# The tokens' product with W1 as three split products, one token tile at a time

### What is the reference?

```python
# x: (2, 2048, 512); all matrices 512x512; LN = layer norm; 32 routed experts and one shared
def xattn(inputs, context, Wq, Wk, Wv, Wcq, Wck, Wcv, gamma, beta, W1, b1):
    a = attention(inputs, inputs, inputs, Wq, Wk, Wv, causal=True) + inputs
    h = LN(a, gamma, beta)
    c = attention(h, context, context, Wcq, Wck, Wcv, causal=False) + h
    h = LN(c, gamma, beta)
    f = relu(einsum('bse,ed->bsd', h, W1) + b1)
    return relu(LN(f + h, gamma, beta))

x = x + xattn(LN(x), ctx, ...)
x = x + ffn(LN(x), ...)     # softmax gate, 4 of 32 experts a token, plus silu(x@sw1)*(x@sw3)@sw2
```

### What was edited?

W1 is split once, behind the first group's V products (the high part by ScalarE, the rest by VectorE, in place of the raw weight). The second norm's tile is transposed, its high part copied by ScalarE to Ts and the rest subtracted from the same PSUM bank by VectorE (split2a, split2b); only then its product f0 or f1 runs, as three products. The second tile's transpose now follows the first tile's bias add (g0). The rest of x for q and v is laid out tile by tile in the memory of V, each tile of it overwritten by the V tile made from it. A half's first step needs the previous group's xn and no longer its lmax; the norm and the transpose have waits of their own for that. The shared expert's raw weight moves to an x buffer, its first load is issued after group 5's xn, and the first two splits of its weights move from behind the steps s of tile 29 and p of tile 30 to behind s and p of tile 31. The statistics of the next group's x come one and a half tiles earlier.

```diff
-        k["xs"] = tuple(at(f"xs_{part}", kb, [P, C, GN], F32R) for part, kb in (("hi", 80), ("lo", 100)))
+        k["xs"] = at("xs_hi", 80, [P, C, GN], F32R), at("xs_lo", 108, [P, QT, C, P], F32R)
+        k["Ts"] = at("Ts", 32, [P, 2, 2, C, P], F32R)
+        k["W1_raw"], k["W1_lo"] = at("W1_raw", 100, [P, C, D]), at("W1_lo", 100, [P, C, D], F32R)
...
-                              raw=at("sw_raw", 100, [P, C, D]),
+                              raw=at("sw_raw", 16, [P, C, D]),
...
-    ("turn2b", "pe", 0.45, 0.7), ("f0", "pe", 3.43, 0), ("g0", "dve", 1.5, 0), ("f1", "pe", 3.43, 0),
-    ("g1", "dve", 1.5, 0), ("stats3", "dve", 1.7, 1.6), ("norm3a", "dve", 1.5, 0), ("norm3b", "dve", 1.5, 0),
+    ("split2a", "dve", 0.75, 0), ("f0", "pe", 2.75, 0), ("g0", "dve", 1.5, 0), ("turn2b", "pe", 0.45, 0.7),
+    ("split2b", "dve", 0.75, 0), ("f1", "pe", 2.75, 0), ("g1", "dve", 1.5, 0), ("stats3", "dve", 1.7, 1.6), ...
...
             if g:
-                needs.append(("lmax", g - 1, h))
+                needs.append(("xn", g - 1, h))
...
+        if name == "norm1a" and g:
+            needs.append(("turn3b", g - 1, h))
+        if name == "turn1a" and g:
+            needs.append(("lmax", g - 1, h))
...
-    x_stats_at = {("s", (s - 1) * GT + 2, groups_of[(s - 1) * GT + 2] - 1): s for s in range(1, B * G)}
+    x_stats_at = {("p", (s - 1) * GT + 1, groups_of[(s - 1) * GT + 1] - 1): s for s in range(1, B * G)}
...
-    shared_split_at = [("s", last_tile - 2, 0), ("p", last_tile - 1, 0), ("h", 0, 0)]
+    shared_split_at = [("s", last_tile, 0), ("p", last_tile, 0), ("h", 0, 0)]
...
 # TensorE
-                    if i:
-                        pe.wait_ge(s["T_copied"][h], 6 * g + 2 * n + 1)
+                    if i and n == 1:
+                        pe.wait_ge(s["f_copied"][h], 2 * g + 1)
+                    elif i:
+                        pe.wait_ge(s["T_copied"][h], 4 * g + n + 1)
...
-                    pe.wait_ge(s["T_copied"][h], 6 * g + 4)
+                    pe.wait_ge(s["h2_split"][h], 2 * g + i + 1)
                     if g == 0:
-                        pe.wait_ge(s["w_loaded"], 64)
-                    if i:
-                        pe.wait_ge(s["f_copied"][h], 2 * g + 1)
+                        pe.wait_ge(s["W1_split"], 1)
                     for e in range(C):
-                        mm = pe.matmul(bank, T[:, h, e, i * P:(i + 1) * P], W1_sb[:, e, :],
-                                       start=(e == 0), stop=(e == C - 1))
+                        mm = matmul(pe, bank, tuple(Ts[:, h, part, e, :] for part in range(2)), tuple(w[:, e, :] for w in W1s),
+                                    e == 0, e == C - 1)
...
 # ScalarE, behind v of the first group
+                    if a == 0 and j == GT - 1:
+                        act.wait_ge(s["W1_loaded"], 16)
+                        act.copy(W1s[0][:], k["W1_raw"][:]).then_inc(s["W1_hi"], 1)
...
 # ScalarE, turn2a and turn2b
+                    if n == 1:
+                        act.copy(Ts[:, h, 0], bank.rearrange("p (c n) -> p c n", c=C)).then_inc(s["h2_hi"][h], 1)
+                        return
...
 # VectorE
+                        low = xs[1][:, a % G * GT:(a % G + 1) * GT, 2 * h:2 * h + 2, :].rearrange("p t e n -> p e t n")
+                        x, high = (v[:, 2 * h:2 * h + 2, :].rearrange("p e (t n) -> p e t n", n=P)
+                                   for v in (ps, xs[0].bitcast(F32)))
+                        dve.tensor_tensor(low, x, high, ALU.subtract).then_inc(s["xs_split"], 1)
...
+                if kind == "v" and a == 0 and j == GT - 1:
+                    dve.wait_ge(s["W1_hi"], 1)
+                    dve.tensor_tensor(W1s[1][:], k["W1_raw"][:], W1s[0][:].bitcast(F32), ALU.subtract
+                                      ).then_inc(s["W1_split"], 1)
...
+                elif name[:6] == "split2":
+                    i = "ab".index(name[6])
+                    dve.wait_ge(s["h2_hi"][h], 2 * g + i + 1)
+                    dve.tensor_tensor(Ts[:, h, 1], bank.rearrange("p (c n) -> p c n", c=C), Ts[:, h, 0].bitcast(F32),
+                                      ALU.subtract).then_inc(s["h2_split"][h], 1)
```

More of the change, by code:

```diff
@@ L111, in kernel_program @@
                               W=[(tiles[n + "_hi"], tiles[n + "_lo"]) for n in ("sw1", "sw3", "sw2")],
-                              raw=at("sw_raw", 100, [P, C, D]), gate=at("gate", 72, [P, 2, GN]), sil=at("sil", 96, [P, 2, GN]),
+                              raw=at("sw_raw", 16, [P, C, D]), gate=at("gate", 72, [P, 2, GN]), sil=at("sil", 96, [P, 2, GN]),
                               xT=[at(f"xT{u}", 140 + 8 * u, [P, C, GN]) for u in range(2)],
@@ L745, in attend_and_tokens @@
     last_tile = B * QT - 1
-    shared_split_at = [("s", last_tile - 2, 0), ("p", last_tile - 1, 0), ("h", 0, 0)]
+    shared_split_at = [("s", last_tile, 0), ("p", last_tile, 0), ("h", 0, 0)]
+    assert all(place_of["xn", B * G - 3, h] < order.index(shared_split_at[0]) for h in range(2))
     x_v = x.rearrange("b (g t p) d -> (b g) p t d", p=P, t=GT)
@@ L759, in attend_and_tokens @@
         Tx = [T[:, h].rearrange("p c n -> p (c n)").rearrange("p (t d) -> p t d", d=D) for h in range(2)]
-        W1_sb = sb("W1_sb", [P, C, D])
+        W1s = sb("W1_hi", [P, C, D], F32R), k["W1_lo"]
+        Ts = k["Ts"]
         gam, bet, b1_sb = sb("gam", [P, D]), sb("bet", [P, D]), sb("b1_sb", [P, D])
@@ L790, in attend_and_tokens @@
         names = ("w_loaded zeros_made spare_stored xn_turned xnT_copied xs_hi xs_split Wv_hi Wv_split "
+                 "W1_loaded W1_hi W1_split "
                  "q_made q_copied v_made v_copied scored max_linked max_ready exped p_turned p_copied pv_used "
@@ L794, in attend_and_tokens @@
                  "bits_made ranks_read slots_ready scattered").split()
-        half_names = ("var_ready rstd_ready h_ready turned T_copied cscored cmax_ready cexped cturned cp_copied c_made "
+        half_names = ("var_ready rstd_ready h_ready turned T_copied h2_hi h2_split cscored cmax_ready cexped cturned cp_copied c_made "
                       "c_copied f_made f_copied x1_ready xn2_ready logits_made lmax_ready lexped x1_stored xn_stored xnT_stored x_again").split()
@@ L807, in _ @@
         def _(sp):
-            sp.dma_start(W1_sb[:], W1.rearrange("(c p) n -> p c n", p=P)).then_inc(s["w_loaded"], 16)
+            sp.dma_start(k["W1_raw"][:], W1.rearrange("(c p) n -> p c n", p=P)).then_inc(s["W1_loaded"], 16)
             for dst, v in ((gam, gamma), (bet, beta), (b1_sb, b1)):
@@ L814, in _ @@
             for step, tokens in plan:
-                if step == ("v", B * G - 1, GT - 1):
-                    sp.wait_ge(s["v_made"], B * G * GT)
-                    shared.load_weight(sp, 0, shared_weights[0])
                 if step == shared_split_at[0]:
@@ L840, in _ @@
                     both(sp, "x1_stored", 16 * B * G)
+                    sp.wait_ge(shared.s["sw_split"], 3)
                     for i in range(3):
@@ L860, in _ @@
                         xn_halves[g] += 1
-                        if xn_halves[g] == 2 and g + 3 < B * G:
+                        if xn_halves[g] == 2 and g + 3 <= B * G:
                             both(sp, "x1_stored", 16 * (g + 1))
-                            norm_x.load(sp, g + 3)
+                            if g + 3 < B * G:
+                                norm_x.load(sp, g + 3)
+                            else:
+                                shared.load_weight(sp, 0, shared_weights[0])
                     if name == "turn3b":
-                        sp.wait_ge(s["T_copied"][h], 6 * g + 6)
+                        sp.wait_ge(s["T_copied"][h], 4 * g + 4)
                         sp.dma_start(xnT_dram[g][:, :, h * (GN // 2):(h + 1) * (GN // 2)], T[:, h]
@@ L954, in attend @@
                         mm = matmul(pe, ps[:, j, :], tuple(w[:, e, j * P:(j + 1) * P] for w in M),
-                                    tuple(x[:, e, :] for x in xs), e == 0, e == C - 1)
+                                    (xs[0][:, e, :], xs[1][:, a % G * GT:(a % G + 1) * GT, e, :]), e == 0, e == C - 1)
                     mm.then_inc(s["q_made"], 1)
@@ L961, in attend @@
                     for e in range(C):
-                        mm = matmul(pe, ps[:, j, :], tuple(x[:, e, j * P:(j + 1) * P] for x in xs),
+                        mm = matmul(pe, ps[:, j, :], (xs[0][:, e, j * P:(j + 1) * P], xs[1][:, a % G * GT + j, e, :]),
                                     tuple(w[:, e, :] for w in Wv), e == 0, e == C - 1)
@@ L1019, in token @@
                 elif name == "cscore":
-                    pe.wait_ge(s["T_copied"][h], 6 * g + 2)
+                    pe.wait_ge(s["T_copied"][h], 4 * g + 2)
                     for i in range(2):
@@ L1039, in token @@
                     i = int(name[1])
-                    pe.wait_ge(s["T_copied"][h], 6 * g + 4)
+                    pe.wait_ge(s["h2_split"][h], 2 * g + i + 1)
                     if g == 0:
```

(22 more changed lines are left out.)

### Where does the old version spend its time?

One profiled execution on the slowest core, in us unless ns is written; L12 is line 12 of the kernel. 1 busy time (PEld: TensorE's weight loads), 2 busy tenths in 40 slices (PEclk: granted clock), 3 DMA queues, 4 the chain that ended last, 5 costly groups with the idle time before them and its releaser, 6 DMA issues. The chain is left out here.

```text
span 2496.1 us, 32443 instructions
## 1 busy us (share of the span) xinstructions
PE 2432.6 (97%) x11640; PEld 1900.7 (76%) x11640; DVE 1304.5 (52%) x2380; ACT 741.0 (30%) x1165; POOL 800.9 (32%) x830
## 2 busy tenths in 40 slices
PE   7999999999999999999999999999999999999997
PEld 5656565466565654787878889898999899999987
DVE  3345646465747454564534454455545545545444
ACT  0322121122222212231223333343433333334333
POOL 1300031213031302120053443464444544435343
PEclk9999999999999999999999999999999999999999
DMA  4101111101111112223454554565554555545453
GB/s 162 53 9 47 46 60 42 44 28 41 43 35 51 50 44 85 93 85 127 141 158 140 186 190 148 174 199 167 168 176 167 195 178 181 159 148 196 155 174 111
DMA packets 141619, 290.62 MB, mean 116 GB/s; under 512 B 25575, under 2 KB 33767, under 8 KB 140513
## 3 DMA queue, kind: packets, MB, share of 16 engines
q1 hardware_dynamic: 97216, 181.91, 21.9%
q0 software_dynamic: 44320, 107.64, 13.4%
HBM read 233.54 MB, written 77.10 MB: 124 GB/s over the span
## 5 line engine op out<-in xcount | busy, mean ns | idle before, releaser
L59 PE MATMUL ps_exp<-xeT_hi,ew_hi 128*128 x1472 | 495.1, 336 | 0.0
L61 PE MATMUL ps_exp<-xeT_hi,ew_lo 128*128 x1472 | 485.0, 329 | 0.0
L60 PE MATMUL ps_exp<-xeT_lo,ew_hi 128*128 x1472 | 484.4, 329 | 0.0
L1527 POOL DMA_INDIRECT out<-yo,slots x160 | 220.1, 1376 | 276.4 <-DVE yo L1678 241.1
L61 PEld LDWEIGHTS ps_exp<-xeT_hi,ew_lo 128*128 128x128 f32 x1472 | 276.3, 188 | 10.2
L60 PEld LDWEIGHTS ps_exp<-xeT_lo,ew_hi 128*128 128x128 f32 x1472 | 276.8, 188 | 9.2
L59 PEld LDWEIGHTS ps_exp<-xeT_hi,ew_hi 128*128 128x128 f32 x1472 | 276.6, 188 | 8.9
L1661 DVE TENSOR_TENSOR gate_e<-ps_exp,sil_e 128x320 f32<-128x320 f32 (+3 forms) x184 | 99.3, 540 | 325.8 <-ACT sil_e L1627 325.8
L276 POOL TENSOR_SCALAR veps<-mv 128x2 f32<-128x2 f32 x64 | 24.0, 375 | 763.3 <-DVE mv L289 763.3
L998 PE MATMUL ps_att<-V,probsT 128*128 128x512 f32 x544 | 248.6, 597 | 3.0 <-ACT probsT L1090 3.0
L979 PE MATMUL ps_att<-xnT,QM 128*128 128x512 f32 (+3 forms) x640 | 245.1, 529 | 0.0
(11 more groups left out here) (205 smaller groups left out, 3870.7 us busy)
## 6 DMA issues: line engine op xcount, KB each, us to landing
w_raw<-in_L_ffn_w SPq DMA_DIRECT2D x98, 1024.0 KB, 5.4
A<-in_x SPq DMA_DIRECT2D x8, 1024.0 KB, 6.0
T<-in_x SPq DMA_DIRECT2D x16, 512.0 KB, 3.5
x<-A SPq DMA_DIRECT2D x16, 512.0 KB, 2.8
xn<-H SPq DMA_DIRECT2D x16, 512.0 KB, 3.1
xn2T<-T SPq DMA_DIRECT2D x16, 512.0 KB, 3.2
xT<-xn2T SPq DMA_DIRECT2D x8, 1024.0 KB, 10.8
x1t<-x SPq DMA_DIRECT2D x8, 1024.0 KB, 6.4
```

Of the source, the lines that this page charges most:

```text
L59: pe.matmul(out, lhsT[0], rhs[0], start=start, stop=False)
L60: pe.matmul(out, lhsT[0], rhs[1], start=False, stop=False)
L61: return pe.matmul(out, lhsT[1], rhs[0], start=False, stop=stop)
L1527: pool.indirect_dma_start(out=out, out_offset=bass.IndirectOffsetOnAxis(ap=slots[:, e, t, 0:1], axis=0), in_=yo[:, t, :], in_offset=None, ...
```

### How long did it take before?

| what | before |
|---|---|
| median of 3 runs | 2495.98 us (2495.58 to 2496.14) |
| the profiled execution's own time | 2498.25 us |
| its span | 2496.1 us |
| TensorE busy (share of the span) | 2432.6 us (97%) |
| TensorE weight loads | 1900.7 us (76%) |
| VectorE busy | 1304.5 us (52%) |
| ScalarE busy | 741.0 us (30%) |
| GpSimd busy | 800.9 us (32%) |

### What happened to the run time?

Change in run time: -0.67%.

| what | before | after |
|---|---|---|
| median | 2496.06 us (2495.58 to 2500.17) | 2479.54 us (2479.06 to 2483.11) |
| ratio | 1 | 0.9933, 95% interval 0.9921 to 0.9944 |
| span of the profiled execution | 2496.1 us | 2478.2 us |

The change takes 16.5 us off. The profiled execution after lasted 2479.96 us.

What follows compares the result with a forecast made beforehand. TensorE, about 96% busy over the first 1100 us, was taken to bound the stage where the change acts. 22.7 - 3 - 3 - 2 + 1 = about 15.7 us off, 2480.3; predicted 2481 us, range 2474 to 2491.

Steps and rivals of the forecast that it cites:

- the W1 product in three split products: W1 product of each of 32 token tiles on TensorE: 0.71 us less per tile, 22.7 us off in all.
- The forecast's price for the split product: TensorE, one tile's W1 product: three passes per chunk at 0.227 us each, 0.68 us a chunk, 2.72 us for four.
- its price for the plain one: TensorE, one token tile's W1 product in plain float32: 3.43 us.
- The other terms of the forecast: Costs of 3, 3 and 2 us for W1's split, shared expert's splits and tile splits; 1 us back from earlier starts.
- The split of W1 behind the first V products: After the first group's V, VectorE stands before the first row maxima: 2 to 4 us of TensorE waiting, counted as 3.
- The shared expert's splits: Behind the last attention product, two VectorE subtractions of 2.3 us precede the first shared product: 4 to 5 us, counted as 3.
- The longer chain of the 32 tiles: Per tile a split of about 0.6 us on VectorE, a ScalarE copy and a hop, mostly covered: 2 us in all.
- The strongest way to slower: TensorE waits 1 us at each of 32 tiles: 32 us outweigh the gain, about 2505 us; slower by over 0.2%: 0.05.
- The earlier starts: Earlier start of the next half's chain and of the statistics of x: may give back 1 or 2 us, summed as 1.

### Why was the prediction right, and where it was not?

The time was forecast at 2481 us and came out at 2479.54, 16.5 us under the kernel before, for a forecast sum of 15.7. **The main cause is the one it named: the W1 product in three split products takes less of TensorE, which is busy 97% of the span.** With that product alone put back to plain float32, all else of the change kept, the kernel took 2501.81 us: 22.3 us more than the changed kernel, and more than the 2496.3 us of the kernel before beside it. The rows agree: the stretch from the first W1 product to the last of the 32 is 21.3 us longer in the trace of the plain form, 0.67 us a tile, where the forecast had 0.71 us a tile and 22.7 us in all. The forecast's price for the split product (2.72 us, from a row of split products) was a little low, and its price for the plain one (3.43 us) right: at the tile that was looked at closely the split form takes 2.86 us, and 0.09 us come back in the transposes ahead of it, 0.35 us long in front of a split product and 0.44 in front of a plain one. The Trainium skill (FP8 and Floating Point Precision, TensorE Precision Notes) says that true FP32 takes four passes through the array; this case's trace agrees, with 0.86 us for a plain float32 chunk (128x128 by 128x512, a quarter of a tile's product), 3.7 times the 0.23 us of each of the three passes that replace it.

The other terms of the forecast (8 us of costs, 1 us given back) came out near in their sum, 5.5 to 5.8 us, and not one by one; that they cancelled is luck:

- *The split of W1 behind the first V products, counted at 3 us, cost 6.* The mechanism was named (VectorE stands before the first row maxima), but not what follows a stop. TensorE waited 3.39 us at 94 us, and then its granted clock was 0.50, the 1.2 GHz level, until 100 us. With the split moved to where VectorE had been idle for 22 us, the kernel took 2472.95 us, 6.6 less; the stretch concerned went from 27.64 to 21.39 us. The Trainium skill (TensorE: Matmul & The Clock Gate, What's actually happening) says that the default state is throttled and activity releases the throttle; the trace agrees in so far as the clock was at 0.50 right behind the stop, at 1.00 again from about 100 us, after TensorE had worked on, and at 1.00 over the same steps where the stop was gone.
- *The shared expert's splits, counted at 3 us behind the last attention product, cost nothing.* The step failed in reading the plan: they come not behind the last attention product but behind the first of the last tile's four product steps. The splits ended at 981.1 us, 12.8 us before the first shared product. With the old places put back the kernel took 2480.58 us, 1.0 more, which can't be told from no difference.
- *The longer chain of the 32 tiles, counted at 2 us, waits 0.6 us for the new subtractions, but crowds VectorE.* The strongest way to slower, a stop at every tile, did not come about: other tiles' products fill the hops. But the denser order of the tokens' steps put two of them before the subtraction that makes the rest of x for group 5. TensorE waited 5.79 us there, 2.72 in the kernel before and 5.26 with the overlap of the halves alone, so this is a cost of the overlap more than of the longer chain. With just these two steps behind the subtraction the wait was 2.89 us and the kernel took 2475.29 us, 4.2 less (3.4 in the traces). Two more waits for the rest of x, 2.12 and 2.59 us for groups 2 and 3, are new in the changed kernel too; no run here took them away.
- *The earlier starts, counted at 1 us to the good, failed.* The statistics of the next group's x don't come earlier, though the description of the change ahead of the prediction says so: they move from behind a tile's last score step to behind the last product step that follows it, one to four steps of the plan later. No run has them alone. The overlap of the halves by itself, put into the kernel before, took 0.13% more time (2502.58 us against 2498.62). It has another use, read from the plan. By the static plan, without it group 3's last use of its x buffer (xn) would stand two steps behind the place where group 6's x, which is loaded into the same buffer, is transposed; such an order can't be walked. It makes room for the longer chain and earned nothing where it ran alone. What the changed kernel would do without it can't be run.
- *A gain that the forecast had no term for, of 3 to 4 us net, stays open.* The product brings 22.3 us, the split of W1 costs 6.6, the crowding 4.2, the old places would cost 1.0 more: -22.3 + 6.6 + 4.2 - 1.0 is -12.5, and -16.5 was measured. By the ratios to the kernel before in place of the medians the rest is 2.6 us and not 4, so its size is rough. One place where the kernel before loses more is seen in the traces: ahead of the first shared product it waited 1.16 and 3.60 us for token steps and then lost an estimated 4.5 us to a clock of 0.50, and the changed kernel does neither. That alone is more than the rest; the new waits of 2.12 and 2.59 us for groups 2 and 3 are among what stands against it. Which part of the change it is owed to stays open. It isn't the places of the shared splits alone (1.0 us), and the overlap alone, in the kernel before, put a wait of 7.10 us there instead; that it is the order of all steps as it fell out of the model of time is a guess, which no run here took apart.

The differences of 6.6 and 4.2 us are of medians of four runs each, whose intervals overlap that of the changed kernel a little (0.9896 to 0.9929 and 0.9898 to 0.9931 against 0.9921 to 0.9944). They are believed because every run of either (at most 2476.97 us) lies under every run of the changed kernel (at least 2479.06), and because nearly the same time is seen to go in the trace, at the place that was altered.

### What carries over to other kernels?

On an engine that is nearly always busy, a cheaper form of its work comes off the end almost whole: price it from start to start between the neighbours on both sides, not from busy times. What is worth a second look is the one-off work that goes with it: put it where its engine is idle, here 20 us earlier. A stop of TensorE can cost more than its length: where the clock fell behind one, some 1.5 to 4.5 us of work went on top. In a plan that every engine walks in order, look on the other engines for what stands right before a step that TensorE waits for; moving two small steps behind it was worth 4 us.

### What was not expected of the hardware?

- What a stop costs in clock did not follow its length. By the granted clocks of the stretches behind them, estimated losses are 2.9 us behind a stop of 3.39 us (0.50 until about 100 us), 4.5 behind 3.60 (0.50 and then 0.69, until 972.5 us), 2.3 behind 5.79 and 1.8 behind 7.10 (0.50 and 0.72, from 978.33 to 983 us). Behind a wait of 2.62 us the clock fell to 0.50 as well, with 1.7 us lost (115.64 to 122 us), and behind waits of 2.12 and 2.59 us in the same trace it stayed at 1.00 (203.44 and 333.17 us).
- Four transposes took 0.35 us in front of a split product and 0.44 us in front of a plain float32 one or a score. The same goes the other way: a split W1 product took 2.79 us between split products and 3.08 to 3.23 us behind a row of eight plain records or more, and such a row took 3.03 to 3.15 us in front of it instead of 3.43. So a price holds for a pair of neighbours, not for one product.
- The same subtraction into the rest of x, written tile by tile with a changed order of axes, took 1.22 us as before (1.22).
